# Bias loads moved to ScalarE's queue, with four small early reads of the weights and the adjacency

### What does this kernel compute?

```python
# x: (64, 256, 512) f32; adj: (256, 256) f32; D = 512, H = 8, HD = 64
h = relu(layernorm(x))
q, k, v = (h @ Wq + bq), (h @ Wk + bk), (h @ Wv + bv)      # split into 8 heads of 64
scores = einsum('bqhd,bkhd->bhqk', q, k) / sqrt(64) + (1 - adj) * -1e9
attn = softmax(scores)
x = x + (einsum('bhqk,bkhd->bqhd', attn, v) @ Wo + bo)
h = relu(layernorm(x))
x = x + (einsum('nm,bmd->bnd', adj, h) @ weight + bias)
```

### What does the change do?

The three bias loads leave SyncE's list and are issued by ScalarE. ScalarE also issues four new loads at the very beginning, each of 8 numbers (32 bytes) from every row whose number is a multiple of four (of every second row for the adjacency, which has 256 rows), one row for each of the 128 partitions, into a new tile that nothing reads. They go in the order W_q, W_k, the three biases, adjacency, W_v, before ScalarE's first wait. At the end SyncE also waits for the four new loads.

```diff
+        visits = sb("visits", [P, 4, 8])
...
+        visited = sem("visited")
...
             load_w("wq", 0)
             load_w("wk", 0)
-            for n, b in enumerate((bq, bk, bv)):
-                sp.dma_start(bias_rows[n * DC:(n + 1) * DC, :], b.rearrange("(c p) -> c p", p=P)).then_inc(bias_loaded, 16)
             load_w("wq", 1)
             load_w("wk", 1)
             sp.dma_start(adjn[:, :, :], adj.rearrange("(t p) m -> p t m", p=P)).then_inc(adj_loaded, 16)
...
             sp.wait_ge(last_stored, len(LAST_PIECES) * 16)
+            sp.wait_ge(visited, 4 * 16)
...
         @block.scalar
         def _(act):
+            def visit(k, source):
+                rows = source.rearrange("(p c) n -> p c n", p=P)
+                act.dma_start(visits[:, k, :], rows[:, 0, 0:8]).then_inc(visited, 16)
+
+            visit(0, Wq)
+            visit(1, Wk)
+            for n, b in enumerate((bq, bk, bv)):
+                act.dma_start(bias_rows[n * DC:(n + 1) * DC, :], b.rearrange("(c p) -> c p", p=P)).then_inc(bias_loaded, 16)
+            visit(2, adj)
+            visit(3, Wv)
```

### What does the profiler show before the change?

How to read it: one execution, slowest core, us unless ns; L and a number is a source line. 1 busy time by engine, 2 the same in 40 slices (tenths; PEclk the granted TensorE clock), 3 DMA queues, 4 the chain that set the end, 5 groups by cost and what they waited for, 6 DMA issues and landing times.

```text
span 341.9 us, 11027 instructions; the slowest of 8 cores (340.0 to 341.9 us)
## 1 busy us (share of the span) xinstructions
PE 334.4 (98%) x4575; PEld 307.0 (90%) x4575; DVE 239.9 (70%) x693; ACT 221.9 (65%) x582; POOL 180.8 (53%) x214
## 2 busy tenths in 40 slices
PE   8989999999999999999999999999999999999996
PEld 8879999999889889999889989898989998999885
DVE  3777868788679665886469766587567764668663
ACT  3777877777877476674766667575666756775440
POOL 2264756665498426373294732765254642874341
DMA  6946700000001030001200011000100001000103
GB/s 179 240 169 130 274 4 2 2 2 4 2 2 33 2 126 2 2 3 52 75 0 3 4 69 57 2 2 3 64 2 2 2 3 63 3 2 2 61 2 123
DMA packets 10953, 15.12 MB, mean 44 GB/s; under 512 B 652, under 2 KB 5272, under 8 KB 10904
## 3 DMA queue, kind: packets, MB, share of 16 engines
q1 hardware_dynamic: 10744, 13.90, 12.8%
q0 software_dynamic: 160, 0.52, 1.0%
HBM read 10.23 MB, written 4.19 MB: 42 GB/s over the span
## 4 chain that ended last, share of the span: by engine, by line
PE 86%; DVE 3%; DMA 3%; SPq 2%; POOL 2%; ACT 2%; issue 2%; POOLq 0%; DVEq 0%; ACTq 0%
PE dense L875 35%; PE dense L819 24%; PE probT L980 9%; PE score L961 7%; PE probT L943 4%; DMA xr<-L_gnn_Wv 3%; PE dense L1102 2%; PE score L1102 1%; PE dense L890 1%; SPq L252 1%; PE dense L1119 1%; PE score L927 1%; POOL prob L380 1%; DVE pT_lo L569 1%; SPq L262 1%
## 5 line engine op out<-in xcount | busy, mean ns | idle before, releaser
L380 POOL TENSOR_TENSOR prob<-prob,rtotal 128x512 f32<-128x512 f32 x64 | 65.8, 1041 | 68.7 <-DVE rtotal L640 68.7
L523 ACT ACTIVATE prob<-logit,low 128x256 f32<-128x256 f32 x128 | 64.2, 503 | 26.7 <-DVE low L692 24.8
L819 PE MATMUL dense<-hT_hi,wq_hi 64*128 64x256 f32 x208 | 58.1, 279 | 0.3
L819 PE MATMUL dense<-hT_hi,wk_hi 64*128 64x256 f32 x208 | 58.1, 279 | 0.0
L819 PE MATMUL dense<-hT_hi,wq_lo 64*128 64x256 f32 x208 | 57.7, 277 | 0.0
L819 PE MATMUL dense<-hT_hi,wk_lo 64*128 64x256 f32 x208 | 57.7, 277 | 0.0
L819 PE MATMUL dense<-hT_lo,wk_hi 64*128 64x256 f32 x208 | 57.6, 277 | 0.0
L819 PE MATMUL dense<-hT_lo,wq_hi 64*128 64x256 f32 x208 | 57.6, 277 | 0.0
L658 DVE SCALAR_TENSOR_TENSOR omain<-probT,bias_cols,orest 64x256 f32<-64x256 f32 x64 | 30.6, 478 | 35.0 <-ACT orest L466 33.9
L343 POOL TENSOR_TENSOR oT_lo<-omain,oT_hi 128x256 fp32r<-128x256 f32 x32 | 23.6, 739 | 58.5 <-ACT oT_hi L470 58.5
L692 DVE CUSTOM_DVE_ANT_0 logit<-score,mask 128x256 f32<-128x256 f32 x128 | 48.7, 419 | 6.2 <-PE score L961 6.2
(11 more groups left out here) (198 smaller groups left out, 1086.8 us busy)
## 6 DMA issues: line engine op xcount, KB each, us to landing
xr<-x SPq DMA_DIRECT2D x7, 512.0 KB, 3.8
out<-xr SPq DMA_DIRECT2D x7, 512.0 KB, 3.0
stage<-L_gnn_Wq SPq DMA_DIRECT2D x4, 256.0 KB, 6.0
stage<-L_gnn_Wk SPq DMA_DIRECT2D x4, 256.0 KB, 6.3
xr<-L_gnn_Wv SPq DMA_DIRECT2D x2, 512.0 KB, 8.3
stage<-L_gnn_Wo SPq DMA_DIRECT2D x4, 256.0 KB, 6.7
stage<-L_gnn_weight SPq DMA_DIRECT2D x4, 256.0 KB, 8.5
xr<-x SPq DMA_DIRECT2D x2, 256.0 KB, 2.9
```

Of the source, the lines that this page charges most:

```text
L380: pool.tensor_tensor(prob[:, e, :, :], prob[:, e, :, :], rtotal[:, e * NT:(e + 1) * NT].unsqueeze(2).to_broadcast((P, NT, N)), ALU.mult).t ...
L523: act.activation(prob[:, e, t, :], logit[:, e, t, :], ACT.Exp, bias=low[:, k:k + 1], scale=-1.0, accum_out=total[:, k:k + 1]).then_inc(exp ...
L819: mm = pe.matmul(accs[part][:, 0:N], (wq, wk)[part][s][own, k, cols(c)], hT_of(n // PAIRS)[m][own, k, :], start=(phase == 0 and k == 0 and ...
```

### How fast was the old version?

| what | value |
|---|---|
| time, median of 3 runs | 342.78 us (342.61 to 342.92) |
| profiled execution, its own time | 343.65 us |
| profiled execution, span of the slowest core | 341.9 us (cores: 340.0 to 341.9) |
| TensorE matmul busy | 334.4 us (98%) |
| VectorE, ScalarE, GpSimd busy | 70%, 65%, 53% |
| granted TensorE clock | 0.999 to 1.0 of full speed on all cores |
| chain that ended last | PE 86%; DVE 3%; DMA 3%; SPq 2%; POOL 2%; ACT 2% |
| DMA, whole span | 10953 packets, 15.12 MB, mean 44 GB/s |

### Faster or slower?

The kernel now needs 0.6% more time.

| | before | with the change |
|---|---|---|
| median | 342.85 us (6 runs, 342.61 to 343.52) | 345.10 us (6 runs, 344.39 to 345.67) |
| ratio | 1 | 1.006, 95% interval 1.0044 to 1.0077 |
| profiled execution: its time, slowest span | 343.65, 341.9 us | 344.39, 342.6 us |
| profiled execution: mean of the 8 spans | 340.7 us | 341.8 us |

The kernel is slower by 0.6%, which is clear of the noise. The profiled execution with the change is the fastest of its six.

What follows compares the result with a forecast made beforehand. TensorE, busy 98% of the span, was taken as the bound, with gains only in its start-up waits for loads. Minus 1.1, minus 0.2, plus 0.3 gave about minus 1.0 us: 341.8 us, range 340.8 to 343.3.

Steps and rivals of the forecast that it cites:

- The place: The start: TensorE, busy 98% of the span, can only win where it idles for a load; nothing after 35 us touched.
- sign of the sum: Whole kernel: minus 1.1, minus 0.2, plus 0.3, about minus 1.0 us, so faster, at chance 0.57.
- 1.1 us gained by closing the gap of SyncE's three bias issues: Start, SyncE's list: W_q's second piece issued 1.37 us sooner, some 300 KB or 1.1 us gained by all later loads.
- TensorE's 1.13 us of idle time for W_v: Start: TensorE waits for W_v's second half, which should land 1.0 to 1.3 us earlier, so most of this goes.
- the small packets, put at 0.3 us and charged to x: Start: 512 packets of 32 bytes, 32 per DMA engine, compete with x; pushing it back 0.3 us gives that much back.
- ScalarE's time for the seven issues: Start, ScalarE: seven added issues at 0.3 to 0.5 us each, 2.1 to 3.5 us, inside 3.83 us idle before h.
- touching the rows shortens the wait for W_q's first piece: Start: ScalarE's 1.08 us wait may shrink through quicker first weight reads; 0 to 0.4 us, 0.2 in the sum.
- The other side: Start: x and first weights slowed by 1.5 us, or ScalarE's issues outlast its idle time; 343.8 us, slower at 0.14.

### Why was the prediction wrong?

The main cause of the measured outcome: the four small reads, 512 packets of 32 bytes issued by ScalarE, slow the large loads beside and behind them, so that the second half of W_v is used (ScalarE begins to round it) 1.36 us later (17.98 instead of 16.62 us in the mean of the cores), and TensorE, which has little slack there, is late: the first mask operation on the scores comes 0.91 us later in the second step and 1.08 us later in the last. This is from one profiled execution; over all executions the mean core is later by 1.55 us. With the reads left out and the biases moved the kernel took 343.01 us against 342.89 (ratio 1.0003, 0.9993 to 1.0013); with them in it took 345.10 against 342.85. With the reads alone, and the biases left on SyncE, it took 343.73 against 342.89 (ratio 1.0034, 1.0022 to 1.0046).

- **The place was right, and the sign of the sum wrong.** The prediction said that the start decides, by the wait for W_v's second half, and forecast 1.0 us less. The start does decide: the shift of the steps is 0.91 us at the second step and 0.86 us at the ninth.
- **Failed step: 1.1 us gained by closing the gap of SyncE's three bias issues.** The prediction read the slow transfers at 4 to 6 us (119 and 95 GB/s) as caused by that gap and took all of it as a gain of every later load. With the biases alone moved, W_q's second piece was issued 1.2 us sooner in the mean of the cores, but the second half of W_v at 8.61 us, not sooner than the 8.54 of before: on core 1 the adjacency's issue lasted 1.95 us instead of 1.08. The transfers from 4 to 6 us ran at 158 GB/s in the mean of the cores, 175 before, and W_v was used 0.19 us sooner, for no change of the time. The gap in the issues had not been what held the stream back; what keeps the transfers slow from 4 to 6 us was not found. The Trainium skill, "DMA: Bandwidth & Descriptors", section "Issuing engines are not separate DMA queues", says that loads issued by several engines run on the same 16 DMA engines and that only the issuing engine's own time is saved; the run with the biases alone agrees, at a ratio of 1.0003.
- **Failed reading: one core for eight.** The prediction took TensorE's 1.13 us of idle time for W_v, read on the slowest core, as what the kernel could win. It was that core's alone. W_v's second half was used at 18.36 us there and at 15.76 to 17.30 us on the other seven, where TensorE did not stand idle for it. The same holds for the slow transfers, 107 GB/s from 4 to 6 us on that core and 175 in the mean of the eight. There was little to win on seven cores, and each of them could lose by a later W_v.
- **Failed term: the small packets, put at 0.3 us and charged to x.** Beside the moved biases they cost some 2.1 us: the kernel lost 2.25 us with them and 0.12 us with the biases alone moved. By themselves they cost 0.84 us. x is not where they were paid for. Its halves' statistics began at 3.72 and 5.16 us, 3.68 and 4.81 before, and the delay of the second half was the same without the small reads (5.15 us); the first scores came 0.19 us later. The price was paid by the loads behind: 314 KB less moved by 16 us. Of the 0.60%, 0.16% were left with half of the packets, and 0.20% with the same bytes in 64 packets. With twice the packets it was 0.76%, by time not clearly more than 0.60%, though W_v came 0.9 us later still. So the loss grows with the packets, but not in proportion. With the reads sent to other addresses, in x, it was 0.72%, so the loss does not come from touching the weights.
- **Right: ScalarE's time for the seven issues.** They ran from 0.73 to 3.74 us, 3.0 us where 2.1 to 3.5 was forecast, and its table load from 3.77 us on was over before h.
- **Not shown: that touching the rows shortens the wait for W_q's first piece.** The prediction allowed 0.2 us for it. ScalarE began on that piece at 7.00 us in the mean of the cores where it had been 7.16, but with the small reads left out it was 7.02 us, so the touch is not needed for that. ScalarE's operation before it, on the first h, began at 6.00 us, 5.97 before, and nothing of the 0.16 us reached the end.
- **The other side was named, with another road to it.** The prediction's way to a loss was a slower x and first weights, at 343.8 us. The loss came through the last of the early loads instead, and a further 0.6 us of it from the cores that drifted apart: the slowest lay 0.6 us above the mean core before and 1.2 us after.

Two points stay open. The first is why the two parts of the change cost more together. The reads alone cost 0.34% and the moved biases 0.03%, together 0.37%, but 0.60% when both are made. By the mean core it is 0.93 and 0.15 us against 1.55, which is more than the executions scatter. With the biases issued between the reads, the last small packet started at 10.0 us in the mean of the cores, without them at 7.6; whether that is the reason was not tested. The second is how the delay reaches so far. The shortfall comes in two parts: 115 KB by 10 us, when the last small packet is under way, no more of it until 14 us, and some 200 KB more from 14 to 16 us, where the transfers run at 183 GB/s in the mean of the cores and ran at 278 before. From 13 to 15 us, 68 packets of 2048 bytes took over 0.7 us each on the eight cores together, against 15 before and a median of 84 ns; what holds them up was not found.

### What carries over to other kernels?

Where a stream of large loads sets the start, a handful of tiny strided reads on another queue is not free: 16 KB in 512 packets cost three times as much here as 16 KB in 64. Count their packets, not only their bytes, and look for the price in the last large load of the stream, not in the one beside them. A gap in a queue's issue times is a gain only if the issue holds the stream back; if the next issues grow longer when it is closed, it did not. And before a wait on one core is counted as a gain, look whether the other cores have it.

### What did the runs show of the hardware?

The 512 packets of 32 bytes kept the DMA engines busy for only 9 ns each by the trace, 0.28 us for each of the 16 engines, and yet a core had moved 314 KB less by 16 us. At the 278 GB/s that the kernel before moved from 14 to 16 us, that is an estimated 1.1 us, four times their own busy time; the 115 KB that were missing by 10 us are 0.4 us. They also took long to land themselves. DMA issues of core 1 with the change (KB each, us from issue to landing):

```profile
visits<-L_gnn_Wq ACTq DMA_DIRECT2D x1, 4.0 KB, 3.2
visits<-L_gnn_Wk ACTq DMA_DIRECT2D x1, 4.0 KB, 4.2
...
visits<-adj ACTq DMA_DIRECT2D x1, 4.0 KB, 6.0
visits<-L_gnn_Wv ACTq DMA_DIRECT2D x1, 4.0 KB, 7.2
```

4 KB that take 7.2 us were not moved ahead of the large loads but between them: the small packets of this core start at times from 2.5 to 10.1 us. The Trainium skill, "DMA: Bandwidth & Descriptors", section "Queues, rings and completion order", states that each DMA engine takes turns between the queues it has work for, and moves a whole packet of descriptors from one before it turns to the next. Small packets that are spread between the large loads agree with it. What a change of queue costs is not measured by itself in any run here, and neither are the same reads on SyncE's queue.
